# First tile alone through the first feed-forward up to its queries; second tile's second half and the halo rows placed among the attention units

## Chip, cores and metric

The kernel runs on the 8 cores of one Trainium2 chip, each core on its own 256 rows of the sequence and without exchange. The metric is the device time in microseconds (us) of the slowest core; the median of 3 runs before the change is 152.45 us.

## What is computed

`x` has 2048 rows of 256. Four blocks add to it, one after the other. Cut to what matters:

```python
x = x + xattn0(layernorm(x), ctx)          # gather of patches, one 256x256 product
x = x + ffn0(layernorm(x))                 # below
x = x + xattn1(ctx, layernorm(x), mask)    # 8 heads, 1601 keys, 256 values
x = x + ffn1(layernorm(x))                 # with a depthwise convolution over 3 rows

def ffn0(x):
    h = layernorm(x, ln1_g, ln1_b)
    h = bitlinear(h, w1, b1)               # rows rounded to 8 bits, weights to -1, 0, 1
    h = gelu(h)                            # 1024 wide
    h = layernorm(h, ln2_g, ln2_b)
    return bitlinear(h, w2, b2)
weight_quant: scale = 1 / mean(|w|); clip(round(w * scale), -1, 1)
```

The mask leaves only the last four key tiles (512 keys) alive; a flag in memory chooses that case at run time, and all that follows is of that case.

## The kernel before

A core holds its 256 rows as two tiles of 128 rows, called tile 0 and tile 1, and a third tile of 2 rows, the halo (the neighbours' rows, which the convolution needs). Every engine has one written-out list of instructions, and only semaphores tie the lists together: what stands in a list behind a waiting instruction waits too. The order of these lists is the subject of the change. PE is the matmul engine, ACT, DVE and POOL are the three elementwise engines.

**First feed-forward.** PE makes the hidden rows (L1263) of the three tiles; DVE takes them out of PSUM (`hidden`, L825), ACT applies gelu (`gelu`, L538) and later the squares for the variance (`centered`, L545). DVE then does `negative_mean` (L831), `gained` (L836), `variance2` (L841), POOL the reciprocal root (`rsqrt`, L366), DVE `normed` (L846) and the row maximum with the scale (`scaled2`, L854 to L673). ACT rounds (`rounded2`, L550), DVE writes bf16 (`quantized2`, L864), PE transposes eight chunks (`turned2`, L1273), ACT copies them out (L555), PE multiplies with the second weight (`down`, L1283), and DVE adds the residual (`second`, L870). For the halo POOL does the normalisation in its own three instructions (L408 to L412). The second weight W_1 is rounded on POOL (L384) and clipped on DVE in two instructions (`weight_clip(1)`, L754 and L756).

**Queries.** `row_norm`, a root on POOL, `queries` (L888) and `query_parts` (L896 to L903) on DVE split a tile's queries in bf16 parts; PE transposes them (L1290, L1294), ACT copies `QA` (L559), DVE copies `QB` (L908).

**Attention.** There are 17 units: 8 heads of tile 0, 8 of tile 1, and one of the halo, which stands at index `HALO_AT`. In pass u of its loop PE does `scores(u)` (L1366, L1368), transposes the weights of unit u-2 (L1384) and multiplies those of unit u-3 with V (L1403). DVE adds the mask and finds the minimum (L1066, called Sc below); ACT does exp of unit u (L593, called Ex) and then copies the transposed weights of unit u-1 out of PSUM (L602, called ET). Every engine has a list `between` of pieces that are put ahead of pass u:

```python
between = [(5, lambda: queries_turned(1)), (8, lambda: turned2(HALO))]        # ACT
between = [(2, lambda: pe.wait_ge(sem["wrec"], 4)),                           # PE
           (5, lambda: query_parts(1)), (7, lambda: turned2(HALO)), (10, lambda: down(HALO)), (12, halo_queries)]
```

**Weights of the last feed-forward.** ACT sums their absolute values (`weight_abs`, L471), PE sums over partitions (`weight_sum`, L1167), DVE makes the scale (`weight_scale`, L743 to L746, semaphore `wrec`), POOL rounds (L384), DVE clips. In the kernel before both `weight_abs` and `weight_sum(2, 2)` are ahead of the attention.

After the attention come the last rows' norms, the second feed-forward and the store.

## Time and profile before

| | |
|---|---|
| median of 3 runs | 152.45 us (152.39 to 152.89) |
| the profiled execution | 152.07 us, span 150.3 us on the slowest core |
| spans of the eight cores | 149.2 to 150.3 us |
| first hidden rows to first scores | 41.0 to 70.8 us |
| attention loop | 70.8 to 116.9 us |
| after the attention | 116.9 to 150.3 us |
| busy | PE 63%, DVE 66%, ACT 52%, POOL 28% |

Times inside the program are counted from the start of the span of core 0. A line of the timeline reads: start, length, engine, line, operation, output<-input, count, and in brackets how long the engine was idle before it and what ended that. "L1066" is a line of the kernel. Where one matmul of a pair is missing from the trace, its weight load (PEld) shows the start.

### The profile page before, as it was taken

Reading aid. Unit: us, or ns where it says so; the run is one execution under the profiler, and the core shown is the slowest. Engines: PE = TensorE matmul, PEld = TensorE weight load, DVE = VectorE, ACT = ScalarE, POOL = GpSimd, SP = SyncE. Lnnn points to the kernel's source line nnn. Section 1 sums busy time; section 2 is a strip of 40 time slices with the busy share of each in tenths; the row PEclk is TensorE's granted clock in tenths of the full one; section 3 lists DMA queues with packets and bytes.
Section 4 is the critical chain, followed back from the end, with each engine's and each line's share of the span. In section 5 each row is a group of like instructions: output and inputs, shape, how many; then the busy total and the mean of one; then the engine's idle time right before and its main releaser. Section 6 shows DMA issues by size and latency. Waiting matters only on the chain.

```text
span 150.3 us, 1869 instructions; the slowest of 8 cores (149.2 to 150.3 us)
## 1 busy us (share of the span) xinstructions
PE 94.9 (63%) x580; PEld 59.0 (39%) x586; DVE 98.7 (66%) x269; ACT 77.7 (52%) x140; POOL 42.8 (28%) x64
## 2 busy tenths in 40 slices
PE   0138579934494102565799999899999338635291
PEld 0125155433322102244156667574647135213270
DVE  0766525399789898558797464768471783989911
ACT  0006256269933997985257756455546104573640
POOL 6005913001198525965360000101000011651000
PEclk9999999965559955555559999999999955555558
DMA  3889436998996100000000000000000000000002
GB/s 86 164 153 186 104 136 153 245 209 246 386 278 236 37 0 0 0 0 7 0 0 0 0 7 0 0 0 0 4 0 0 0 0 0 0 2 0 0 11 79
DMA packets 7711, 10.25 MB, mean 68 GB/s; under 512 B 1408, under 2 KB 6272, under 8 KB 7696
## 3 DMA queue, kind: packets, MB, share of 16 engines
q1 hardware_dynamic: 5792, 8.54, 21.0%
q10 hardware_dynamic: 1712, 0.94, 3.2%
q0 software_dynamic: 192, 0.59, 1.0%
q8 instruction: 7, 0.11, 0.3%
q14 instruction: 8, 0.07, 0.2%
HBM read 9.81 MB, written 0.26 MB: 67 GB/s over the span
## 4 chain that ended last, share of the span: by engine, by line
PE 37%; DVE 29%; DMA 12%; POOL 8%; issue 8%; ACT 4%; DVEq 0%; PEldq 0%; POOLq 0%; ACTq 0%
PE banks L1403 11%; PE banks L1384 7%; DMA arena<-in_ctx,idx 5%; DMA Krow<-in_k 5%; PE banks L1368 4%; DVE arena L825 3%; PE banks L1366 3%; POOL rc L366 2%; PE banks L1464 2%; DVE arena L1091 2%; POOL arena L412 2%; DMA lens_i<-in_lens 2%; DVE W L754 2%; DVE arena L1083 2%; ACT arena L638 2%
## 5 line engine op out<-in xcount | busy, mean ns | idle before, releaser
L1066 DVE CUSTOM_DVE_ANT_0 arena<-banks,masktail 128x512 f32<-128x512 f32 (+1 forms) x17 | 11.7, 687 | 10.5 <-PE banks L1368 10.0
L1403 PE MATMUL banks<-arena,V 128*32 128x128 f32 x128 | 17.6, 283 | 0.0
L602 ACT ACTIVATE arena<-banks 128x512 f32<-128x512 f32 (+1 forms) x17 | 9.7, 572 | 14.1 <-PE banks L1384 14.1
L366 POOL TENSOR_TENSOR rc<-r,halfpow 128x1 f32<-128x1 f32 (+3 forms) x6 | 5.3, 880 | 38.5 <-DVE r L1035 16.6
L593 ACT ACTIVATE arena<-arena,mn 128x512 f32<-128x512 f32 (+1 forms) x17 | 12.2, 718 | 7.1 <-DVE mn L1066 7.1
L1403 PEld LDWEIGHTS banks<-arena,V 128*32 128x32 f32 x128 | 13.1, 113 | 3.2 <-issue 3.0
L1384 PE MATMUL banks<-ident,arena 128*128 128x128 f32 (+1 forms) x68 | 11.8, 299 | 0.3 <-PE banks L1399 0.3
L1384 PEld LDWEIGHTS banks<-ident,arena 128*128 128x128 f32 (+1 forms) x68 | 7.6, 149 | 5.4 <-ACT arena L593 3.9
L1368 PE MATMUL banks<-KB,QB 64*128 64x512 bf16 x16 | 7.1, 441 | 2.5 <-ACT QA L559 1.2
L384 POOL TENSOR_SCALAR staged<-staged,wrec 128x2048 f32<-128x2048 f32 x3 | 5.9, 1970 | 9.1 <-DVE wrec L745 9.1
L1273 PE MATMUL banks<-ident,q 128*128 128x128 bf16 (+1 forms) x24 | 2.4, 260 | 8.5 <-DVE q L864 8.5
L471 ACT ACTIVATE W<-staged 128x2048 bf16<-128x2048 f32 x4 | 7.6, 1894 | 0.0
L366 POOL TENSOR_TENSOR rp<-r,halfpow 128x1 f32<-128x1 f32 (+1 forms) x3 | 1.6, 541 | 20.0 <-DVE r L880 20.0
L482 ACT ACT_TABLE_LOAD x1 | 1.3, 1283 | 11.6 <-issue 11.6
L1444 PE MATMUL banks<-ident,arena 128*128 128x128 f32 x16 | 4.5, 434 | 4.1 <-ACT arena L635 4.1
L638 ACT ACTIVATE arena<-arena,convb,convw 128x256 f32<-128x256 f32 x8 | 4.7, 598 | 4.3 <-DVE arena L1083 4.1
L1283 PE MATMUL banks<-W,q2T 128*128 128x256 bf16 (+1 forms) x24 | 4.8, 365 | 2.4 <-ACT q2T L555 2.4
L538 ACT ACTIVATE arena<-arena 128x512 f32<-128x512 f32 (+1 forms) x6 | 3.7, 624 | 4.7 <-DVE arena L825 4.7
L369 POOL DMA_INDIRECT arena<-in_ctx,idx x3 | 3.1, 1038 | 9.9 <-DVE idx L716 9.3
L1273 PEld LDWEIGHTS banks<-ident,q 128*128 128x128 bf16 (+1 forms) x24 | 1.8, 124 | 9.3 <-DVE q L864 9.1
L1366 PE MATMUL banks<-KA,QA 128*128 128x512 bf16 x11 | 4.9, 448 | 0.8 <-issue 0.8
L1263 PE MATMUL banks<-W,q1T 128*128 128x512 bf16 (+1 forms) x11 | 4.6, 589 | 1.1 <-DVE wrec L745 1.1
(231 smaller groups left out, 252.7 us busy)
## 6 DMA issues: line engine op xcount, KB each, us to landing
staged<-in_w SPq DMA_DIRECT2D x4, 1024.0 KB, 16.5
Krow<-in_k SPq DMA_DIRECT2D x1, 512.0 KB, 7.5
...
```

The source lines that it names most:

```text
L366: g.tensor_tensor(out, var, halfpow[0:out.shape[0], 0:out.shape[1]], ALU.pow).then_inc(sem["rstd"], 1)
L384: g.tensor_scalar(Wst[i], Wst[i], wrec[:, i:i + 1], ROUND, ALU.mult, ALU.add).then_inc(sem["wround_last"], 1)
L471: A.activation(W16[i][:, :], Wst[i][:, :], ACT.Abs, accum_out=asum[:, i:i + 1]).then_inc(sem["wabs"], 1)
L593: A.activation(Ex[0:n, u % 2, :], Sc[0:n, u % 2, :], ACT.Exp, bias=mn[0:n, u:u + 1], scale=-1.0, accum_out=esum[0:n, u:u + 1]).then_inc(se ...
L602: A.activation(ET[:, i % 2, 0:b - a, 0:n], bank(4 + i % 2)[:, 0:(b - a) * P].rearrange("p (a n) -> p a n", n=P)[:, :, 0:n], ACT.Copy).then ...
L638: A.activation(cv0[:, c, :], hh[:, c, 1:1 + ROWS], ACT.Identity, bias=convb[:, c:c + 1], scale=convw[:, c, 1:2]).then_inc(sem["cv0"], 1)
L1066: V_.tensor_tensor_reduce(Sc[0:n, u % 2, a * P:b * P], bank(i % 2)[0:n, 0:(b - a) * P], mask[0:n, a * P:b * P], 1.0, 3.0e38, ALU.add, ALU. ...
L1283: last = M(psD[t][0:n, :], q2T[:, t, k, 0:n], w0bT[:, k, :], start=k == 0, stop=k == HK - 1)
L1366: M(o, QA[:, t, h, :], KA[:, h, :], start=True, stop=False)
L1368: last = M(o, QB[r, t, h // 2, :], KB[r, h // 2, :], start=False, stop=True)
L1384: last = TR(bank(4 + i % 2)[:, (j - a) * P:(j - a) * P + n], Ex[0:n, u % 2, j * P:(j + 1) * P], ident[0:n, 0:n])
L1403: last = M(o, v[:, h * DH:(h + 1) * DH], ET[:, i % 2, j - a, :], start=first, stop=final)
```

## The change

Tile 0 alone is taken from the hidden rows to its queries, and what belongs to tile 1 and the halo is put behind it or into the lists `between`. Banks are moved so that this fits, the first feed-forward's transposed rows q1T leave in one copy, the halo unit goes from index 13 to 15, and the clip of W_1 is split round `quantized2(0)`. The core of the diff:

```diff
-HALO_AT = 13
+HALO_AT = 15
...
+        Q2_BANK = (6, 6, 3)
+        WSUM_BANK = (0, 7, 3)
+        RSTD2, RSTD3 = (6, 7, 9), (8, 10, 11)
...
# POOL
+            rsqrt(RSTD2[0], rc2[:, 0:1], r2[:, 0:1])
             pool.wait_ge(ld["ld_mrow"], 16)
...
-            for t in range(TILES):
-                rsqrt(6 + t, rc2[:, t:t + 1], r2[:, t:t + 1])
+            rsqrt(RSTD2[1], rc2[:, 1:2], r2[:, 1:2])
+            rsqrt(RSTD3[0], rp3[:, 0:1], r3[:, 0:1])
+            rsqrt(RSTD2[HALO], rc2[0:2, HALO:NT], r2[0:2, HALO:NT])
...
# ACT
             gelu(0)
+            centered(0)
             gelu(1)
-            centered(0)
             keys_turned(2)
+            rounded2(0)
+            centered(1)
+            turned2(0)
+            keys_turned(3)
             gelu(2)
...
-            centered(1)
+            keys_turned(4)
+            keys_turned(5)
+            queries_turned(0)
             centered(2)
-            rounded2(0)
-            weight_abs(2)
-            turned2(0)
-            rounded2(1)
-            weight_abs(3)
-            turned2(1)
-            for g in range(3, KGROUPS):
-                keys_turned(g)
-            queries_turned(0)
...
-                between = [(5, lambda: queries_turned(1)), (8, lambda: turned2(HALO))]
+                between = [(2, lambda: rounded2(1)), (4, lambda: turned2(1)), (7, lambda: queries_turned(1)), (8, lambda: weight_abs(2)),
+                           (9, lambda: weight_abs(3)), (11, lambda: turned2(HALO))]
...
# DVE
             hidden(0)
-            weight_clip(1)
             hidden(1)
             negative_mean(0)
             gained(0)
+            variance2(0)
+            negative_mean(1)
+            normed(0)
+            scaled2(0)
+            weight_clip(1)
+            quantized2(0)
+            weight_clip_low(1)
             hidden(2)
...
+            variance2(1)
+            second(0)
+            row_norm(0, X2, "X2", 1, bn3, mv3, r3)
             negative_mean(2)
-            scaled2(0)
-            variance2(1)
+            queries(0)
+            query_parts(0)
+            queries_turned(0)
             gained(1)
             normed(1)
...
+                between = [(1, lambda: scaled2(1)), (2, lambda: variance2(HALO)), (3, lambda: quantized2(1)),
+                           (5, lambda: second(1)), (5, lambda: row_norm(1, X2, "X2", 2, bn3, mv3, r3)), (6, lambda: queries(1)), (6, lambda: query_parts(1)),
+                           (8, lambda: queries_turned(1)), (9, lambda: scaled2(HALO)), (10, lambda: weight_scale(2, 2)), (10, edge_weight), (10, lambda: quantized2(HALO)),
+                           (12, lambda: second(HALO)), (12, lambda: row_norm(HALO, X2, "X2", 3, bn3, mv3, r3)), (13, lambda: queries(HALO)), (14, halo_queries),
+                           (14, lambda: weight_clip(2)), (16, lambda: weight_clip(3))]
...
# PE
+            pe.wait_ge(sem["hp"], 4)
             turned2(0)
-            pe.wait_ge(sem["hp"], 2 * NT)
             pe.wait_ge(sem["Kab"], 2)
             down(0)
-            turned2(1)
-            down(1)
-            weight_sum(2, 2)
+            keys_turned(KGROUPS - 1)
...
+                def weight_sums():
+
+                    pe.wait_ge(sem["QB"], TILES)
+                    weight_sum(2, 2)
+                    pe.wait_ge(sem["wrec"], 4)
+
+                between = [(4, lambda: turned2(1)), (5, lambda: down(1)), (7, lambda: query_parts(1)), (10, weight_sums), (11, lambda: turned2(HALO)),
+                           (12, lambda: down(HALO)), (14, halo_queries)]
                 late = [(12, lambda: weighted_rows(0)), (19, halo_rows)]
```

The two sums over absolute weights on ACT, ahead of the attention, beside the roundings (L550) and copies (L555) of tiles 0 and 1, before:

```order
L550 ACTIVATE arena<-arena,roundcol,sc 128x1024 [waits sc2]
L471 ACTIVATE W_2,asum<-staged 128x2048 [waits ld_w2]
L555 ACTIVATE q2T<-banks 128x1024 [waits q2T_ps]
L550 ACTIVATE arena<-arena,roundcol,sc 128x1024 [waits sc2]
L471 ACTIVATE W_3,asum<-staged 128x2048 [waits ld_w3]
L555 ACTIVATE q2T<-banks 128x1024 [waits q2T_ps]
```

and now, among the attention's Ex (L589, of units 7 to 10) and ET (L598, of units 6 to 8):

```order
L557 ACTIVATE QA<-banks 128x1024 [waits Q_ps]
L589 ACTIVATE arena,esum<-arena,mn 128x512 [waits ET_ps,Sc]
L598 ACTIVATE arena<-banks 128x512 [waits pv_ps,ET_ps]
L472 ACTIVATE W_2,asum<-staged 128x2048 [waits ld_w2]
L589 ACTIVATE arena,esum<-arena,mn 128x512 [waits ET_ps,Sc]
L598 ACTIVATE arena<-banks 128x512 [waits pv_ps,ET_ps]
L472 ACTIVATE W_3,asum<-staged 128x2048 [waits ld_w3]
L589 ACTIVATE arena,esum<-arena,mn 128x512 [waits ET_ps,Sc]
L598 ACTIVATE arena<-banks 128x512 [waits pv_ps,ET_ps]
```

The copy of tile 1's QA (L557) stands ahead of Ex of unit 7, the two sums (L472) ahead of Ex of units 8 and 9.

On PE, from the end of the rows of tile 0 to the queries' transposes, before (L1273 `turned2`, L1283 `down`, of tiles 0 and 1, L1167 `weight_sum(2, 2)`):

```order
L1273 MATMUL banks<-ident,q 128x128 [waits q2]
L1273 MATMUL banks<-ident,q 128x128 x7
L1283 MATMUL banks<-W_1,q2T 128x256 [waits w16,q2T,Kab,hp]
L1283 MATMUL banks<-W_1,q2T 128x256 x7
L1273 MATMUL banks<-ident,q 128x128 [waits q2]
L1273 MATMUL banks<-ident,q 128x128 x7
L1283 MATMUL banks<-W_1,q2T 128x256 [waits q2T,w16]
L1283 MATMUL banks<-W_1,q2T 128x256 x7
L1167 MATMUL banks<-asum,ones 128x2 [waits wrec,wabs]
```

and now in the loop, the last rows of pass 9 and the first of pass 10 (L1408 V product of unit 6, L1371 and L1373 scores of unit 10, L1389 transposes of unit 8):

```order
L1408 MATMUL banks<-arena,V 32x128 [waits ET]
L1408 MATMUL banks<-arena,V 32x128 x3
L1167 MATMUL banks<-asum,ones 128x2 [waits wabs,wrec,QB]
L1371 MATMUL banks<-KA,QA 128x512 [waits QA,Sc,wrec]
L1373 MATMUL banks<-KB,QB 128x512 [waits QB]
L1389 MATMUL banks<-ident,arena 128x128 [waits ET,Ex]
```

The sum L1167 waits for `wabs` (ACT) between passes 9 and 10, and the first score of unit 10 waits for `wrec`, which DVE makes from that sum.

## Rows read from the trace of the kernel before

**Rows 1.** The page: busy tenths of PE, granted clock in tenths, 40 slices.

```profile
PE   0138579934494102565799999899999338635291
...
PEclk9999999965559955555559999999999955555558
```

**Rows 2.** Chain that ended last: start, length, what.

```profile
63.28 2.67 POOL arena L412
...
69.67 1.03 ACT QA L559
```

**Rows 3.** Timeline, DVE and POOL: start, length, what.

```profile
42.61 2.12 POOL L389 TENSOR_TENSOR arena<-arena 128x1024 bf16<-128x1024 f32 x1
...
43.21 2.61 DVE L754 TENSOR_SCALAR W<-staged 128x2048 bf16<-128x2048 f32 x1
...
47.36 3.07 POOL L399 TENSOR_TENSOR X1b<-X,row_d 128x256 f32<-128x256 f32 x3
...
48.31 1.54 DVE L836 SCALAR_TENSOR_TENSOR arena<-arena,nmean,row_h 128x1024 f32<-128x1024 f32 x1
...
88.61 1.22 DVE L754 TENSOR_SCALAR W<-staged 128x2048 bf16<-128x2048 f32 x1
```

**Rows 4.** Timeline, tile 0 from its rounding to the first Sc.

```profile
58.40 0.67 DVE L864 TENSOR_SCALAR q<-arena 128x1024 bf16<-128x1024 f32 x1
...
61.36 1.86 PE L1283 MATMUL banks<-W,q2T 128*128 128x256 bf16 x8 [1.21 <-ACT q2T L555]
...
63.68 0.47 DVE L870 SCALAR_TENSOR_TENSOR XB<-banks,dq,X1b 128x256 f32<-128x256 f32 x1
...
72.99 0.69 DVE L1066 CUSTOM_DVE_ANT_0 arena<-banks,masktail 128x512 f32<-128x512 f32 x1 [0.89 <-PE banks L1368]
```

**Rows 5.** Timeline, passes 8 and 9 at full clock, PE and ACT.

```profile
90.00 0.66 PE L1384 MATMUL banks<-ident,arena 128*128 128x128 f32 x4
...
90.58 1.06 PE L1403 MATMUL banks<-arena,V 128*32 128x128 f32 x8
...
92.21 0.66 PE L1384 MATMUL banks<-ident,arena 128*128 128x128 f32 x4
...
91.25 0.72 ACT L593 ACTIVATE arena<-arena,mn 128x512 f32<-128x512 f32 x1
...
92.91 0.60 ACT L602 ACTIVATE arena<-banks 128x512 f32<-128x512 f32 x1 [0.84 <-PE banks L1384]
```

**Rows 6.** Line L471, ns of one: least/median/most.

```profile
L471 ACT ACTIVATE W<-staged x4: 1893/1894/1897, 23.2 to 62.2; 128x2048 bf16<-128x2048 f32 x4
L471 ACT ACTIVATION_READ_ACCUMULATOR W<-staged x4: 185/186/188, 25.0 to 64.0; 128x1 f32 x4
```

**Rows 7.** Timeline, sum and scale of the second weight.

```profile
39.38 0.59 PE L1167 MATMUL banks<-asum,ones 128*128 128x1 f32 x2
...
40.33 0.16 DVE L745 RECIPROCAL wrec<-wmean 128x1 f32<-128x1 f32 x1
```

**Rows 8.** PE busy, clock: core 0, then core 6.

```profile
46.65:50.50 3.85, 0.00 (x0) 1.00 0.36 130
...
46.00:48.00 2.00, 0.10 (x4) 1.00 0.40 140
...
48.20:49.00 0.80, 0.00 (x0) 0.50 0.12 44
```

**Rows 9.** Stretch: PE, PEld, DVE, ACT, POOL busy, clock.

```profile
73.79:79.20 5.41, 5.41 (x19) 2.89 (x20) 5.14 (x13) 2.92 (x8) 2.51 (x2) 0.50 0.00 0
```

**Rows 10.** Timeline, scores of units 2 and 10, end of halo and loop.

```profile
73.79 0.58 PE L1366 MATMUL banks<-KA,QA 128*128 128x512 bf16 x1 [0.82 <-issue]
...
94.23 0.39 PE L1366 MATMUL banks<-KA,QA 128*128 128x512 bf16 x1
...
112.33 0.47 DVE L961 SCALAR_TENSOR_TENSOR arena<-banks,resum,c 16x256 f32<-16x256 f32 x1
...
115.86 1.06 PE L1403 MATMUL banks<-arena,V 128*32 128x128 f32 x8
```

More of the change, by code:

```diff
@@ L523, in _ @@
             keys_turned(0)
-            q1T_bank = (5, 6, 7)
-            for t in range(NT):
-                n = N_OF[t]
-                act.wait_ge(sem["q1T_ps"], t + 1)
-                A.activation(q1T[:, :, t * P:t * P + n], bank16(q1T_bank[t])[:, 0:DK * n].rearrange("p (k n) -> p k n", k=DK), ACT.Copy).then_inc(sem["q1T"], 1)
+            act.wait_ge(sem["q1T_ps"], NT)
+            A.activation(q1T[:, :, :], bank16(5)[:, 0:DK * COLS].rearrange("p (k n) -> p k n", k=DK), ACT.Copy).then_inc(sem["q1T"], 1)
             A.activation(warm[:, :], roundcol[:, :], ACT.Gelu).then_inc(sem["a_step"], 1)
@@ L554, in turned2 @@
                 act.wait_ge(sem["q2T_ps"], t + 1)
-                A.activation(q2T[:, t, :, 0:n], bank16(6)[:, 0:HK * n].rearrange("p (k n) -> p k n", k=HK), ACT.Copy).then_inc(sem["q2T"], 1)
+                A.activation(q2T[:, t, :, 0:n], bank16(Q2_BANK[t])[:, 0:HK * n].rearrange("p (k n) -> p k n", k=HK), ACT.Copy).then_inc(sem["q2T"], 1)
             def queries_turned(t):
@@ L995, in _, with edge_weight @@
             gained(0)
+            variance2(0)
[5 more added lines that the diff above has]
+            weight_clip_low(1)
             hidden(2)
-            negative_mean(1)
-            variance2(0)
-            normed(0)
+            variance2(1)
+            second(0)
+            row_norm(0, X2, "X2", 1, bn3, mv3, r3)
             negative_mean(2)
-            scaled2(0)
-            variance2(1)
+            queries(0)
+            query_parts(0)
+            queries_turned(0)
             gained(1)
             normed(1)
-            variance2(HALO)
-            quantized2(0)
-            scaled2(1)
-            quantized2(1)
-            second(0)
-            row_norm(0, X2, "X2", 1, bn3, mv3, r3)
-            queries(0)
-            query_parts(0)
-            weight_scale(2, 2)
-            settled()
-            dve.wait_ge(ld["ld_c2"], 16)
-            step(V_.tensor_scalar(wq4e[0:2, :], wq[0:2, 2:3], tab["edge"][0:2, :], None, ALU.mult))
-            queries_turned(0)
-            scaled2(HALO)
+            def edge_weight():
+                settled()
+                dve.wait_ge(ld["ld_c2"], 16)
+                step(V_.tensor_scalar(wq4e[0:2, :], wq[0:2, 2:3], tab["edge"][0:2, :], None, ALU.mult))
             def last_tiles():
@@ L1246, in _ @@
                 for k in range(DK):
-                    last = TR(bank16(q1T_bank[t])[:, k * n:(k + 1) * n], q1[0:n, t, k * P:(k + 1) * P], ident16[0:n, 0:n])
+                    last = TR(bank16(5)[:, k * COLS + t * P:k * COLS + t * P + n], q1[0:n, t, k * P:(k + 1) * P], ident16[0:n, 0:n])
                 last.then_inc(sem["q1T_ps"], 1)
@@ L1254, in _ @@
                 n = N_OF[t]
-                pe.wait_ge(sem["q1T"], (1, 2, 3)[t])
+                pe.wait_ge(sem["q1T"], 1)
                 if t == 0:
                     pe.wait_ge(sem["X1"], NT)
+                elif t == HALO:
                     pe.wait_ge(sem["wrec"], 2)
-                elif t == HALO:
                     pe.wait_ge(sem["Kab"], 1)
@@ L1264, in _ @@
                     last.then_inc(sem["up_ps"], 1)
-            for g in range(3, KGROUPS):
+            for g in range(3, KGROUPS - 1):
                 keys_turned(g)
@@ L1272, in turned2 @@
                 for k in range(HK):
-                    last = TR(bank16(6)[:, k * n:(k + 1) * n], q2[0:n, t % 2, k * P:(k + 1) * P], ident16[0:n, 0:n])
+                    last = TR(bank16(Q2_BANK[t])[:, k * n:(k + 1) * n], q2[0:n, t % 2, k * P:(k + 1) * P], ident16[0:n, 0:n])
                 last.then_inc(sem["q2T_ps"], 1)
@@ L1331, in attend @@
                 ng = len(cs)
-                between = [(2, lambda: pe.wait_ge(sem["wrec"], 4)),
-                           (5, lambda: query_parts(1)), (7, lambda: turned2(HALO)), (10, lambda: down(HALO)), (12, halo_queries)]
+                def weight_sums():
[4 more added lines that the diff above has]
+                           (12, lambda: down(HALO)), (14, halo_queries)]
                 late = [(12, lambda: weighted_rows(0)), (19, halo_rows)]
```

29 lines of the change are left out of this document (13 added, 16 removed).

## The prediction

> **What bounds the kernel now.** I read the page's slices first [rows 1]. PE works little in slices 12 to 17, from 45 to 68 us, and fully from slice 19 to 30, with the clock at its lower level, 1.2 GHz, until about 79 us and at 2.4 GHz from there to the end of the attention. So there are two stages: one chain of small steps on all engines ahead of the attention, and then a loop that PE fills. The chain of waits says what the first ends on [rows 2]: the halo's normalisation on POOL, 2.67 us for its last instruction alone, then tile 0's root, which stands behind it in POOL's list, and at last the copy of QA. The timeline of tile 0 gives the steps [rows 4]: its bf16 rows are there at 59.07, its residual starts at 63.68, Sc of unit 0 at 72.99. In the loop I read two passes at full clock [rows 5]: the transposes of one pass start at 90.00, those of the next at 92.21, so a unit costs PE 2.2 us. ACT needs 0.72 for Ex with 0.19 for its sum and 0.60 for ET, and has 0.7 to 0.8 left in each pass. From the scores of unit 2 at 73.79 to those of unit 10 at 94.23 are 20.4 us, and the loop ends at 116.9 [rows 10].
>
> **The head, step by step.** All times are of core 0. The hidden rows of tile 0 wait for one copy of q1T, not for `wrec`: 0.3 earlier. Without the clip between them the four L825 end at 44.75, the mean is there at 44.95, `gained(0)` ends at 46.2, the squares on ACT at 46.25, the root on POOL (0.56) at 47.05. `negative_mean(1)` stands ahead of `normed(0)` and waits for gelu(1), 47.7, so `normed(0)` runs from 47.95 to 49.45, the maximum and scale to 51.05. DVE then takes the first clip of W_1. It costs 1.22 alone and took 2.61 while POOL wrote the keys' low part [rows 3]: of 1.5 us side by side, DVE lost 1.4. Now POOL's X1b, 3.07 for three, has been pushed behind the root and the mask, to 48.75 to 51.8, so I take the clip to end at 53.0, not 52.4, and `quantized2(0)` at 53.75. Transposes 1.03, copy 1.0, product 1.86 [rows 4] and their gaps give the residual at 58.0; norm 1.33; the root comes at once, 60.0; the parts 2.0; transposes and QA 2.2. The scores of unit 0 can start at 64.3, 6.4 earlier. But `gained(1)` and `normed(1)`, 1.3 each, stand ahead of the loop on DVE, and its branch takes 0.9 as before. Sc of unit 0 starts at 67.5 for 72.99 [rows 4]: **5.5 us earlier**. Tile 1's work and the halo's on POOL no longer delay tile 0.
>
> At the clip a page is to be weighed. DVE's two-input `gained` took 1.54 beside X1b [rows 3] and 1.28 alone, and so I gave `normed(0)`, which has two inputs too and now runs beside POOL's mask, 0.2. The Trainium skill ("GPSIMD Engine Reference", section Specifications) says that GpSimd shares its SBUF interfaces with VectorE, in contention with instructions of two SBUF inputs. If that meant a full stop, as the clip shows it, the head would be some 1.1 us later; the row speaks against it.
>
> **Units 2 to 9.** Moved into the loop on PE: `turned2(1)`, 0.6 at full clock, and `down(1)`, 0.95 (half of the 1.86 of [rows 4]). On DVE `scaled2(1)` (1.7) is put before Sc of unit 1, `quantized2(1)` before unit 3, `second(1)` and its norm (1.4) before unit 5. Walked through pass by pass, PE waits 0.25 for Sc of unit 1, 0.3 for the bf16 rows of tile 1 (POOL's halo work, 6.2 us from 71.9 on, holds DVE there), 0.75 for the copy of q2T, since ACT first needs ET of unit 2, and 0.7 before unit 8, since QA of tile 1 is copied only after ET of unit 5 while its scores come one pass later. That is 2.0. PE loses two halo pieces here (0.7), and 0.5 goes in the slow first passes and rounding. The clock came back after 5.5 us of work without a gap [rows 9]; I take the same again, so it rises at 74 for 79.2, and the low stretch is as long as before. Scores of unit 2 at 68.3 and the end of pass 9 at 92.05 are 23.75 apart for 20.4: **+3.3**.
>
> **The sums over the weights.** This is the dearest part. `weight_abs` costs 1.89 + 0.19 [rows 6], 2.0 pipelined, and ahead of the loop it lay in ACT's idle time. Now two stand ahead of Ex of units 8 and 9. The first starts behind ET of unit 6 at 89.45 and ends at 91.45; Ex 8 and ET 7 take till 92.9; the second ends at 94.9. PE's list has `weight_sum` at the start of pass 10, which PE reaches at 92.05. It waits 2.9, then sum, scale and the way back, 0.9: from the start of L1167 to the end of the reciprocal it was 1.1 at the low clock [rows 7]. The scores of unit 10, and everything behind them on PE, start at 95.95: **+3.9**. The bounds: even with no backlog on ACT, ET of unit 7 ends 1.9 after the pass begins, the second sum 2.0 later, and the pass is 2.2 long [rows 5]: 1.75 + 0.9 = 2.7 at least; with a DVE that is busy when the sum arrives, 4.5.
>
> **The clock.** PE is idle through that wait but for one small sum. On core 6 the clock was high with 0.10 us of work in 2 us and at 0.5 right after; on core 0 it outlasted 3.85 us of idleness, and fell after one more burst of 0.64 us [rows 8]. So I expect it to fall in the wait or shortly after, on most cores, and to come back after 3.4 to 5.5 us of work. In that time PE runs at half its pace: a loss of 1.7 to 2.7, I take **+2.2**. Its bounds are 0 (it outlasts the wait) and 3.
>
> **Units 10 to 16.** The halo's transposes and product (0.7) now lie here. The halo at index 15 has its V product in the last pass but one; the two-row sum L1315 behind it needs DVE's L961, 0.47 with a reciprocal and the ways, 0.8 [rows 10], and PE waits for it with the last unit's product behind. Before, two more units lay between. Clips of W_2 and W_3 ahead of units 14 and 16 (1.9 each) are hidden by the halo's long scores, 1.9; without that cover PE would wait up to 1. **+1.5**. After the loop all stays.
>
> **The sum:** −5.5 + 3.3 + 3.9 + 2.2 + 1.5 = +5.4. The profiled execution took 152.07 us with a span of 150.3, 0.4 under the median 152.45. On the execution that gives 157.5, on the median 157.8. A measurement of this kernel can tell 0.3%, 0.46 us, from no change.
>
> **The rivals.**
> - *The clock holds* through the wait. For it: core 0's 3.85 us [rows 8]. The other terms stand: 152.45 + 3.2 = 155.6. 0.26.
> - *Faster.* PE finds the sums done at pass 10, and waits of units 2 to 9 vanish: ACT's 0.7 of idle time per pass would have to swallow the two sums, 4.0 us. It decides where ACT ends the second sum before PE ends pass 9, that is if ACT is 2.9 earlier there than I have it. Without the wait alone the sum is −5.5 + 3.3 + 1.5 = −0.7; with the 2.0 gone too, −2.7; I take the middle, −1.7: 150.8. Against it: list order forces ET of unit 7 ahead of the second sum. 0.12.
> - *No change*: the sums cost only their lower bound 2.7, the clock holds, and the 2.0 of small waits are not there: −5.5 + 1.3 + 2.7 + 1.5 = 0.0, 152.4. 0.05.
> - *DVE is fully stopped by POOL* in two-input instructions: `normed(0)` is 1.1 later, and so is the head: 158.9. In a sentence by itself: this is the rule of the Trainium skill named above, taken at its hardest. 0.05.
> - That the change does not do what it says has no chance: the order of the lists shows the moves.
>
> **Numbers.** Forecast 0.52, the clock's rival 0.26, faster 0.12, none 0.05, DVE's stop 0.05. Slower is 0.83, the same 0.05, faster 0.12. The range goes from 153.5, between the clock's rival with its bounds (−1.2 for the wait, −1 for the head) and no change (155.6 − 1.2 − 1.0 = 153.4), to 160.3: the forecast with clock 3 for 2.2, wait 4.5 for 3.9 and the head 1.1 later. Outside lie faster, no change and little else.
>
> **What would show it.** Right: Sc of unit 0 near 67.5; two L472 of 1.89 between Ex of units 7 and 9; PE idle for 3 to 4 us ahead of the scores of unit 10, released by ACT and then DVE; a granted clock of 0.5 for some us behind it; a gap of 0.8 on PE ahead of L1315. Wrong: a wait under 1.5 us at unit 10, a first Sc before 66 or after 69, or a loop from scores 2 to its end shorter than 45 us (it was 43.1, and my terms make it 54).

## The result, and the profile after

The changed kernel takes **159.68 us** (median of 4 runs, 159.02 to 160.11) against 152.42 for the kernel before on the same chip: a ratio of 1.046, with a 95% interval of 1.041 to 1.051. It is slower, by 7.0 us by the ratio and 7.3 by the medians; ratios and their intervals leave out the few executions in which the cores of one die ran slower at a lower clock. The profiled execution took 159.32, with a span of 157.6 on its slowest core, core 4; spans are 154.4 to 157.6.

The page of the profile, busy tenths and granted clock in 40 slices of 3.9 us, to set beside [rows 1]:

```profile
PE   0039589833950545497999838999999508644290
...
PEclk9999999997595555555599995569999995775558
```

With the slices counted from 0, the clock was at its upper level from slice 21 to the end of the attention before; now it is up for slices 20 to 23, falls for two and a half and comes back. PE's "38" in slices 23 and 24 holds the wait in which it falls. The timeline of core 4 shows where the time goes. First the head, answering to [rows 4]; columns as there:

```profile
43.73 1.28 DVE L836 SCALAR_TENSOR_TENSOR arena<-arena,nmean,row_h 128x1024 f32<-128x1024 f32 x1
...
46.36 1.28 DVE L846 SCALAR_TENSOR_TENSOR arena<-arena,rc,row_h 128x1024 f32<-128x1024 f32 x1
...
46.67 1.53 POOL L398 TENSOR_SCALAR masktail<-masktail,nbattn 128x512 f32<-128x512 f32 x1
...
49.30 1.35 DVE L750 TENSOR_SCALAR W<-staged 128x2048 bf16<-128x2048 f32 x1
50.58 1.20 DVE L864 TENSOR_SCALAR q<-arena 128x1024 bf16<-128x1024 f32 x1
...
65.84 0.69 DVE L1066 CUSTOM_DVE_ANT_0 arena<-banks,masktail 128x512 f32<-128x512 f32 x1 [1.17 <-issue]
```

Sc of unit 0 starts at 65.84 here, and at 64.5 to 65.8 on the eight cores (mean 65.4); before it was 71.6 to 73.0 (mean 72.1). The change gains 6.7 us up to there. Then units 2 to 9:

```profile
66.59 0.61 PE L1371 MATMUL banks<-KA,QA 128*128 128x512 bf16 x1 [2.05 <-DVE mn L1066]
...
70.83 2.34 POOL L413 TENSOR_TENSOR arena<-arena,row_h 2x1024 f32<-2x1024 f32 x1
...
71.27 2.46 DVE L864 TENSOR_SCALAR q<-arena 128x1024 bf16<-128x1024 f32 x1 [1.83 <-ACT arena L548]
...
73.25 2.68 POOL L415 TENSOR_TENSOR arena<-arena,row_h 2x1024 f32<-2x1024 f32 x1
...
73.65 0.68 DVE L1066 CUSTOM_DVE_ANT_0 arena<-banks,masktail 128x512 f32<-128x512 f32 x1
...
73.78 1.03 PE L1272 MATMUL banks<-ident,q 128*128 128x128 bf16 x8 [0.92 <-DVE q L864]
...
87.47 0.38 PE L1371 MATMUL banks<-KA,QA 128*128 128x512 bf16 x1 [0.70 <-ACT QA L557]
```

DVE's rounding of tile 1 took 2.46 us, not the 0.67 of tile 0 in [rows 4], and PE waited 0.92 for it. The clock rose at 78.2 us on this core, at 77.1 to 78.2 on three others, and at 71.7 to 72.7 on the remaining four; on those four the way from the scores of unit 2 to those of unit 9 takes 21.6 us, on the late ones 22.9. Then pass 10, answering to the scores of unit 10 in [rows 10]:

```profile
89.28 1.90 ACT L472 ACTIVATE W<-staged 128x2048 bf16<-128x2048 f32 x1
...
90.90 1.06 PE L1408 MATMUL banks<-arena,V 128*32 128x128 f32 x8
...
92.36 1.90 ACT L472 ACTIVATE W<-staged 128x2048 bf16<-128x2048 f32 x1
...
94.60 0.35 PE L1167 MATMUL banks<-asum,ones 128*128 128x2 f32 x2 [2.64 <-ACT W L472]
...
95.26 0.17 DVE L741 RECIPROCAL wrec<-wmean 128x2 f32<-128x2 f32 x1
...
95.48 0.61 PE L1371 MATMUL banks<-KA,QA 128*128 128x512 bf16 x1 [0.52 <-DVE wrec L741]
95.52 1.98 POOL L387 TENSOR_SCALAR staged<-staged,wrec 128x2048 f32<-128x2048 f32 x1 [3.82 <-DVE wrec L741]
...
95.66 2.38 DVE L864 TENSOR_SCALAR q<-arena 2x1024 bf16<-2x1024 f32 x1
```

PE has finished pass 9 at 91.96, and its next score starts at 95.48. Three stretches of the same core, the wait, what follows, and what follows that (busy times of the five engines, granted clock, DMA):

```profile
91.96:95.48 3.52, 0.35 (x2) 0.30 (x3) 0.38 (x3) 3.09 (x6) 0.00 (x0) 0.96 0.00 0
95.50:105.25 9.75, 9.60 (x43) 5.62 (x44) 4.24 (x7) 2.78 (x7) 1.98 (x1) 0.50 0.00 0
105.50:115.00 9.50, 9.50 (x56) 5.36 (x56) 8.98 (x24) 3.33 (x8) 3.06 (x3) 1.00 0.01 2
```

The clock outlasts most of the wait, falls at its end, and stays at 0.5 (1.2 GHz) for some 10 us in which PE is busy 9.60 of 9.75. It was so on seven cores; on core 3 it was low for 3.3 us only. From the scores of unit 10 to the end of the loop core 3 takes 26.17 us, the seven others 28.3 to 28.9; core 3, then core 4:

```profile
95.19:121.36 26.17, 25.17 (x154) 15.00 (x154) 19.32 (x48) 11.62 (x26) 5.02 (x4) 0.93 0.00 1
95.48:124.40 28.92, 27.93 (x154) 16.23 (x154) 19.34 (x48) 11.62 (x26) 5.04 (x4) 0.83 0.00 1
```

The end of the loop on core 4:

```profile
120.08 1.90 PE L1404 MATMUL banks<-V,arena 128*16 128x256 f32 x8
122.82 0.59 PE L1314 MATMUL banks<-arena,c 16*2 16x256 f32 x2 [0.84 <-DVE arena L961]
123.34 1.06 PE L1408 MATMUL banks<-arena,V 128*32 128x128 f32 x8
```

**The sum.** On core 0 before and core 4 after, the slowest of each: head −7.15, scores 2 to the end of pass 9 +5.0 (25.4 for 20.4), the wait +3.5, from scores 10 to the loop's end +6.2 (28.9 for 22.7): +7.55, where the spans differ by 7.3.

### The profile page after: what moved, and what is told of

It reads as the page before. It is cut to its first block, busy times and chain, and to the rows that moved or that the text cites. A ratio compares the mean times of both kernels' runs of the same rounds, so it can differ in the third digit from the quotient of the medians.

```text
span 157.6 us, 1873 instructions; the slowest of 8 cores (154.4 to 157.6 us)
## 1 busy us (share of the span) xinstructions
PE 102.1 (65%) x586; PEld 60.6 (38%) x586; DVE 100.4 (64%) x269; ACT 77.3 (49%) x138; POOL 42.0 (27%) x64
## 4 chain that ended last, share of the span: by engine, by line
PE 46%; DVE 32%; ACT 9%; issue 6%; POOL 3%; DMA 1%; DVEq 1%; PEldq 0%; ACTq 0%; POOLq 0%
PE banks L1408 10%; PE banks L1389 6%; PE banks L1192 4%; PE banks L1282 3%; PE banks L1373 3%; PE banks L1371 3%; DVE q L864 2%; PE banks L1262 2%; DVE arena L1091 2%; PE banks L1469 2%; DVE arena L846 2%; POOL arena L372 2%; DVE arena L1083 2%; ACT arena L634 2%; PE banks L1272 2%
## 5 line engine op out<-in xcount | busy, mean ns | idle before, releaser
L1408 PE MATMUL banks<-arena,V 128*32 128x128 f32 x128 | 20.2, 310 | 0.0
L589 ACT ACTIVATE arena<-arena,mn 128x512 f32<-128x512 f32 (+1 forms) x17 | 12.2, 719 | 12.3 <-DVE mn L1066 12.1
L598 ACT ACTIVATE arena<-banks 128x512 f32<-128x512 f32 (+1 forms) x17 | 9.7, 569 | 16.3 <-PE banks L1389 16.3
L1408 PEld LDWEIGHTS banks<-arena,V 128*32 128x32 f32 x128 | 14.5, 124 | 4.3 <-issue 3.4
L369 POOL TENSOR_TENSOR rc<-r,halfpow 128x1 f32<-128x1 f32 (+3 forms) x6 | 3.9, 656 | 41.0 <-DVE r L1033 15.4
L1389 PE MATMUL banks<-ident,arena 128*128 128x128 f32 (+1 forms) x68 | 13.2, 325 | 0.0
L1389 PEld LDWEIGHTS banks<-ident,arena 128*128 128x128 f32 (+1 forms) x68 | 8.5, 162 | 5.5 <-issue 4.1
L1371 PE MATMUL banks<-KA,QA 128*128 128x512 bf16 x16 | 7.7, 484 | 4.0 <-DVE mn L1066 2.1
L387 POOL TENSOR_SCALAR staged<-staged,wrec 128x2048 f32<-128x2048 f32 x3 | 5.9, 1975 | 9.9 <-DVE wrec L741 9.9
L1373 PE MATMUL banks<-KB,QB 64*128 64x512 bf16 x16 | 7.7, 482 | 0.0
L472 ACT ACTIVATE W<-staged 128x2048 bf16<-128x2048 f32 x4 | 7.6, 1898 | 0.0
L864 DVE TENSOR_SCALAR q<-arena 128x1024 bf16<-128x1024 f32 (+1 forms) x3 | 6.0, 2011 | 1.8 <-ACT arena L548 1.8
L870 DVE SCALAR_TENSOR_TENSOR XB<-banks,dq,X1b 128x256 f32<-128x256 f32 (+1 forms) x3 | 1.4, 480 | 9.0 <-PE banks L1282 9.0
L1192 PE MATMUL banks<-arena 128*128 128x256 f32 (+1 forms) x12 | 5.6, 644 | 0.8 <-ACT arena L503 0.8
L1282 PE MATMUL banks<-W,q2T 128*128 128x256 bf16 (+1 forms) x24 | 4.8, 366 | 1.2 <-ACT q2T L553 1.2
```

Source lines behind the costliest of these rows:

```text
L472: A.activation(W16[i][:, :], Wst[i][:, :], ACT.Abs, accum_out=asum[:, i:i + 1]).then_inc(sem["wabs"], 1)
L589: A.activation(Ex[0:n, u % 2, :], Sc[0:n, u % 2, :], ACT.Exp, bias=mn[0:n, u:u + 1], scale=-1.0, accum_out=esum[0:n, u:u + 1]).then_inc(se ...
L598: A.activation(ET[:, i % 2, 0:b - a, 0:n], bank(4 + i % 2)[:, 0:(b - a) * P].rearrange("p (a n) -> p a n", n=P)[:, :, 0:n], ACT.Copy).then ...
L864: V_.tensor_scalar(q2[0:n, t % 2, :], t2[0:n, t % 2, :], ROUND, None, ALU.subtract).then_inc(sem["q2"], 1)
L1192: M(psX[t][0:n, :], zT0[:, k, cols[t]], WinT[:, k, :], start=k == 0, stop=False)
L1282: last = M(psD[t][0:n, :], q2T[:, t, k, 0:n], w0bT[:, k, :], start=k == 0, stop=k == HK - 1)
```

## The experiments

All ratios are to the kernel before, run on the same chip. The chip is not the same for all experiments: where two experiments are compared, the first figure is from their medians and the second from their ratios.

**The weight sums alone.** The kernel before, with `weight_abs`, `weight_sum` and `weight_scale` moved into the loop as the change has them, and nothing else of it but the bank, POOL's rounding of the two weights and the later clips that go with them:

```diff
-            weight_abs(2)
...
-            weight_abs(3)
...
-                between = [(5, lambda: queries_turned(1)), (8, lambda: turned2(HALO))]
+                between = [(5, lambda: queries_turned(1)), (8, lambda: turned2(HALO)), (8, lambda: weight_abs(2)), (9, lambda: weight_abs(3))]
...
-            weight_sum(2, 2)
+                def weight_sums():
...
+                    weight_sum(2, 2)
+                    pe.wait_ge(sem["wrec"], 4)
```

> The kernel before with one part of the change: the two sums over absolute weights go to ACT ahead of Ex of units 8 and 9, PE's sum to pass 10 with its wait for the scale, and rounding and clips of the last two weights behind them. Tile 1's work and the halo stay as before. Theory W (the wait at pass 10, and a clock that falls in it and stays low for about 10 us as in the changed kernel): PE idle about 3.7 us ahead of the scores of unit 10, then about 10 us at clock 0.5, 152.4 + 3.7 + 4.5 = 160.6. Theory V (the wait costs its 3.7 and the clock little): 156 to 157.5. Theory T (the loss of the change is tile 1's work in the loop, and the sums are hidden by ACT's idle time): under 154.

Measured: 159.13 us, 1.046 (1.038 to 1.054): +6.6 us, 7.0 by the ratio. The sums by themselves cost about what the whole change loses. Theory W had 160.6; the clock was low for 3.4 us on three cores and for 6.6 to 6.9 on five, and not for 10.

**The change without the sums in the loop.** The two sums on ACT go ahead of the attention; the rest stays, PE's sum in pass 10 too:

```diff
+            weight_abs(2)
             keys_turned(4)
...
             centered(2)
+            weight_abs(3)
...
-                between = [(2, lambda: rounded2(1)), (4, lambda: turned2(1)), (7, lambda: queries_turned(1)), (8, lambda: weight_abs(2)),
-                           (9, lambda: weight_abs(3)), (11, lambda: turned2(HALO))]
+                between = [(2, lambda: rounded2(1)), (4, lambda: turned2(1)), (7, lambda: queries_turned(1)),
+                           (11, lambda: turned2(HALO))]
```

> The changed kernel with ACT's two sums over absolute weights ahead of the attention, in ACT's idle time (behind the load of exp's table, and behind the halo's squares); PE and DVE as in the changed kernel. Theory W: PE's idle time at pass 10 shrinks from 3.5 to about 1 us (the way to DVE and back), the clock stays high, 159.7 - 2.6 - 5 = 152; scores of unit 0 at most 0.3 later. Theory V: 157. Theory T: 157 or more, since passes 2 to 9 and 11 on stay as they are.

Measured: 154.04, 1.013 (1.005 to 1.020). It gains 5.6 on the change (5.1 by the ratios), and the clock no longer falls in the loop on any core, so the sums are the dearest part. Sc of unit 0 starts at 65.4 on the mean, as in the change: ahead of the loop the sums delay nothing there. But it is not the 152 that I expected: a loss of 1.5 to 1.9 us is left that the sums don't explain.

**The wait elsewhere.** ACT's sums stay at units 8 and 9; PE's sum goes to pass 12, its wait for `wrec` to pass 14, DVE's scale to unit 12:

```diff
-                           (8, lambda: queries_turned(1)), (9, lambda: scaled2(HALO)), (10, lambda: weight_scale(2, 2)), (10, edge_weight), (10, lambda: quantized2(HALO)),
+                           (8, lambda: queries_turned(1)), (9, lambda: scaled2(HALO)), (10, lambda: quantized2(HALO)),
+                           (12, lambda: second(HALO)), (12, lambda: row_norm(HALO, X2, "X2", 3, bn3, mv3, r3)), (12, lambda: weight_scale(2, 2)), (12, edge_weight), (13, lambda: queries(HALO)), (14, halo_queries),
...
-                    pe.wait_ge(sem["wrec"], 4)
...
+                           (12, lambda: down(HALO)), (12, weight_sums), (14, lambda: pe.wait_ge(sem["wrec"], 4)), (14, halo_queries)]
```

> The changed kernel with ACT's sums where they are (ahead of Ex of units 8 and 9), but PE's sum two passes later, DVE's scale ahead of unit 12 and PE's wait for the scale ahead of pass 14. It tells whether ACT's load in itself costs anything. Theory W: no wait of over 1 us at pass 10, PE waits there at most 1 us for ET or Ex, clock stays high, 151 to 152.5. Rival A (ACT's 4 us are too much for the loop wherever PE's sum is): PE waits 2 us or more in passes 9 to 11 and the time is 156 or more.

Measured: 156.03, 1.023 (1.013 to 1.033): a miss, some 4 us above what I expected. The time is rival A's, but not its cause: pass 10 did lose its wait (9 to 10 took 2.2 us). A new one came in pass 14. The timeline of core 0 of this kernel, DVE, POOL and PE:

```profile
98.17 1.98 POOL L387 TENSOR_SCALAR staged<-staged,wrec 128x2048 f32<-128x2048 f32 x1 [8.06 <-DVE wrec L741]
...
100.64 1.96 POOL L387 TENSOR_SCALAR staged<-staged,wrec 128x2048 f32<-128x2048 f32 x1
...
100.86 1.89 DVE L888 TENSOR_SCALAR arena<-XB,mv,rq 2x256 f32<-2x256 f32 x1
...
102.85 0.25 PE L1300 MATMUL banks<-ident,arena 2*128 2x2 f32 x2 [1.53 <-issue]
```

The halo's centred rows, a DVE instruction that took 0.40 in the kernel before, took 1.89: it ends 0.15 after POOL's rounding. PE waits 1.53 on every core for what follows from it, and on five of the eight the clock fell again for some 3 us.

**The price of the clock.** The change with 14 matmuls without a use put ahead of PE's sum, so that PE works through the wait:

```diff
                     pe.wait_ge(sem["QB"], TILES)
+                    for k in range(14):
+                        M(bank(2), ident16[:, :], KA[:, k % HEADS, :], start=True, stop=True)
                     weight_sum(2, 2)
```

> The changed kernel with 14 matmuls of 128x512 bf16 into a free bank ahead of the sum in pass 10 (work that nobody reads), about 3.0 us at full clock, so that PE is busy while ACT does its sums. The wait itself stays, 3.5 us. It measures what the clock's fall costs. Theory W: clock stays at 1.0 from its rise to the end of the loop, 159.7 - 4.5 = 155 (154.5 to 156). Theory V (the clock's fall costs little): 159 to 160.

Measured: 156.74, 1.030 (1.020 to 1.039). Scores 10 start at 95.63 on core 4, as in the change (95.48), and yet the kernel is 2.9 us faster (2.5 by the ratios). The timeline, then a stretch behind it and the whole way from the scores of unit 10 to the end of the loop, with the clock:

```profile
91.80 3.19 PE L1336 MATMUL banks<-KA,ident 128*128 128x512 bf16 x14
94.83 0.28 PE L1167 MATMUL banks<-asum,ones 128*128 128x2 f32 x2
95.63 0.39 PE L1373 MATMUL banks<-KA,QA 128*128 128x512 bf16 x1 [0.52 <-DVE wrec L741]
```

```profile
97.00:110.00 13.00, 12.17 (x86) 7.81 (x86) 10.73 (x27) 5.99 (x14) 3.70 (x4) 1.00 0.00 1
95.63:120.46 24.83, 23.15 (x152) 14.26 (x154) 19.25 (x48) 11.62 (x26) 5.03 (x4) 1.00 0.00 1
```

The wait stands and the clock stays up, on all eight cores: its fall costs 2.5 to 2.9 us of the kernel's time, and the bare wait is the 2.7 (2.6 by the ratios) between this kernel and the one with the sums ahead. In the stretch itself the fall costs more: 28.92 on core 4 of the change against 24.83 here, 4.1 us. PE was busy 27.93 for 23.15, so 4.8 more by its slower pace, and 0.7 of that was taken out of PE's small waits. On core 3, where the clock was low for 3.3 us, it costs 1.3. The kernel with the wait filled comes to its pass 10 later, by 0.6 us on the mean of the cores (L1167), which takes back a part.

**Where the rest is lost.** Four kernels start from the one with the sums ahead (154.04). The first puts PE's wait for `wrec` one pass later:

```diff
-                    pe.wait_ge(sem["wrec"], 4)
...
+                between = [(4, lambda: turned2(1)), (5, lambda: down(1)), (7, lambda: query_parts(1)), (10, weight_sums), (11, lambda: pe.wait_ge(sem["wrec"], 4)), (11, lambda: turned2(HALO)),
```

> The second experiment's kernel (sums ahead of the attention), and PE's wait for the scale moved from pass 10 to pass 11, so that the way PE, DVE, PE lies beside pass 10. Theory: PE's remaining idle time of 0.9 ahead of the scores of unit 10 goes, 154.0 - 0.9 = 153.1. Rival (that time is slack, ACT or DVE is late behind it anyway): 154.0.

Measured: 154.95, 1.019 (1.011 to 1.026). No gain. The wait ahead of unit 10 went (pass 9 to 10 took 2.45 us for 3.1), but pass 10 to 11 grew from 2.9 to 3.6, since PE met the next wait in its place, 1.08 for 0.33: DVE's rounding of the halo rows, 2.38 us beside POOL's rounding of the weights. On PE of core 4:

```profile
97.56 0.33 PE L1274 MATMUL banks<-ident,q 2*128 2x2 bf16 x8 [1.08 <-DVE q L866]
```

The second starts the halo's normalisation on POOL later, behind DVE's rounding of tile 1:

```diff
-                between = [(1, lambda: scaled2(1)), (2, lambda: variance2(HALO)), (3, lambda: quantized2(1)),
+                between = [(1, lambda: scaled2(1)), (3, lambda: quantized2(1)), (4, lambda: variance2(HALO)),
```

> The second experiment's kernel, and the halo's variance on DVE goes from ahead of unit 2 to ahead of unit 4, behind the rounding of tile 1, so that POOL's halo instructions start later. Theory P (POOL's two-input instructions hold DVE's rounding L864, 2.46 us for 0.67): L864 takes 0.67 to 0.8, Sc of unit 3 is 1.7 earlier, PE's wait of 0.9 ahead of the transposes of tile 1 goes, and the time falls by 0.9 to 1.5, 152.5 to 153.1. Rival (PE at the low clock is what bounds these passes): L864 short but 153.7 to 154.2.

Measured: 152.26, 0.999 (0.995 to 1.003): 1.8 us gained (2.1 by the ratios) by moving one instruction of 0.14 us. DVE and POOL on core 4:

```profile
71.07 0.69 DVE L866 TENSOR_SCALAR q<-arena 128x1024 bf16<-128x1024 f32 x1 [1.89 <-ACT arena L548]
...
72.28 0.14 DVE L843 TENSOR_SCALAR r<-gvar 2x1 f32<-2x1 f32 x1
...
74.42 2.34 POOL L413 TENSOR_TENSOR arena<-arena,row_h 2x1024 f32<-2x1024 f32 x1
```

With POOL idle the same instruction takes 0.69 for 2.46. The clock rose at 72 to 75 us on all cores; without the move it rose at 72.7 on one core and at 76.4 to 80 on seven. The way from the scores of unit 2 to those of unit 9 took 21.1 to 21.6 us here, 22.9 to 23.8 on those seven, and 21.6 on the one with the early rise. So most of the gain came by the earlier rise, and at most 0.5 by the shorter rounding alone.

The third puts the halo's row sum behind the last V product:

```diff
-                late = [(12, lambda: weighted_rows(0)), (19, halo_rows)]
+                late = [(12, lambda: weighted_rows(0))]
...
                 attend(nkt, kt0)
+                halo_rows()
```

(On DVE, `weighted(1)` goes ahead of `halo_third()`.)

> The second experiment's kernel, and the sum over the halo's rows on PE goes behind the last unit's V product; DVE copies the weighted values of tile 1 ahead of the halo's third residual. Theory: PE's wait of 0.84 for DVE in the last pass goes, the rest of the chain to the last rows stays: 154.0 - 0.8 = 153.2. Rival (the DVE work moved behind is on the path too): 153.8 to 154.

Measured: 153.13, 1.005 (1.001 to 1.008): 0.9 less (1.2 by the ratios), as expected, though the two intervals overlap. The traces bear it out: from PE's scores of unit 15 to the first transposes behind the loop (L1309) core 4 takes 8.0 us for 9.1. The wait of 0.8 was on the path.

The fourth (called e8 below) has all three moves, and ACT's copies of q2T and QA of tile 1 stand behind Ex of units 3 and 6, ahead of ET of units 2 and 5, instead of ahead of Ex of units 4 and 7. Of its diff, the lists of ACT:

```diff
-                between = [(2, lambda: rounded2(1)), (4, lambda: turned2(1)), (7, lambda: queries_turned(1)), (8, lambda: weight_abs(2)),
-                           (9, lambda: weight_abs(3)), (11, lambda: turned2(HALO))]
+                between = [(2, lambda: rounded2(1)), (11, lambda: turned2(HALO))]
+                inner = [(3, lambda: turned2(1)), (6, lambda: queries_turned(1))]
```

> All four moves on the changed kernel: sums ahead of the attention, PE's wait for the scale a pass later, the halo's variance later, the halo's row sum last; and ACT's two copies of tile 1 (q2T, QA) ahead of ET of units 2 and 5 instead of behind it. Theory: the terms add, 154.0 - 0.9 - 1.0 - 0.8 - 0.7 = 150.6, 1% under the kernel before, so that the head's gain of 6 us is partly kept. Rival (with every wait gone PE's moved work and the low clock still hold it): 152 to 153, no faster than before.

Measured: 151.11, 0.992 (0.989 to 0.996): 0.8% faster than the kernel before, half a microsecond short of my sum. One move more gives the kernel called e9 (in its expectation and those behind it TensorE is PE, VectorE is DVE and GpSimd is POOL), the halo's rounding on DVE ahead of the scale of the weights:

```diff
-                           (8, lambda: queries_turned(1)), (9, lambda: scaled2(HALO)), (10, lambda: weight_scale(2, 2)), (10, edge_weight), (10, lambda: quantized2(HALO)),
+                           (8, lambda: queries_turned(1)), (9, lambda: scaled2(HALO)), (10, lambda: quantized2(HALO)), (10, lambda: weight_scale(2, 2)), (10, edge_weight),
```

> The version of e8_all_together with one move more: VectorE rounds the halo's normalized rows (quantized2 of the halo) ahead of its scale of tile 2's weights in unit 10, so that GpSimd's rounding does not lie beside it. Theory: the rounding takes 0.7 to 0.8 us instead of 2.38, TensorE no longer waits 1.08 us for it, pass 10 to 11 is 2.9 us instead of 3.6, and the time is 150.4 us, 0.7 below e8's 151.1. Rival: the scale that now comes later holds GpSimd's own rounding of tile 2, whose wait takes the place: 151.1.

Measured: **149.99**, 0.988 (0.982 to 0.993), the fastest of the study: 1.1 us less than the one before it, 0.75 by the ratios, whose intervals overlap. Core 4:

```profile
88.97 0.68 DVE L870 TENSOR_SCALAR q<-arena 2x1024 bf16<-2x1024 f32 x1
...
90.08 1.97 POOL L387 TENSOR_SCALAR staged<-staged,wrec 128x2048 f32<-128x2048 f32 x1 [1.15 <-DVE wrec L747]
```

The rounding is 0.68 for 2.38, PE's wait for it is gone, and pass 10 to 11 takes 2.85 on this core for 3.64.

**A clock that comes back earlier.** e10 is e9 with five matmuls without a use ahead of the scores of unit 2:

```diff
+                def fill():
+                    for k in range(5):
+                        M(bank(2), ident16[:, :], KA[:, k, :], start=True, stop=True)
-                between = [(4, lambda: turned2(1)), ...
+                between = [(2, fill), (4, lambda: turned2(1)), ...
```

> e9 with five matmuls of 128x512 without a use (into bank 2, overwritten later) ahead of the scores of unit 2, where TensorE otherwise waits 1.8 to 2.1 us for VectorE's row mean. Theory: the wait is what keeps the granted clock low in units 2 to 4; it rises some 3 us earlier than at 72 to 75.5 us and the time falls by up to 1.5 us, to 149. Rival: the clock rises where it rose, and the time is e9's, or up to 0.5 above where the filling outlasts the wait.

Measured: 151.22, 0.989 (0.984 to 0.994), against 0.988 without the filling: no gain. The first half of the theory held, the clock rose at 66 to 70 us and not at 72.7 to 75. But nothing came of it: unit 7 started at 82.3 on core 4, where it had started at 82.5, since tile 1's queries were not there:

```profile
78.92 0.54 POOL L369 TENSOR_TENSOR rp<-r,halfpow 128x1 f32<-128x1 f32 x1
...
79.49 0.15 DVE L892 TENSOR_SCALAR rq<-rp 128x1 f32<-128x1 f32 x1 [2.14 <-POOL rp L369]
...
81.53 0.62 PE L1295 MATMUL banks<-ident,QPa 128*128 128x128 bf16 x8 [1.92 <-DVE QPa L906]
```

On five cores the clock fell behind that wait, for 3.3 to 3.5 us. Their loops end at 113.2 to 115.8 us, those of the three others at 112.5 to 112.7, and without the filling they end at 112.6 to 113.5.

**The root of tile 1 first.** So I put that root ahead of the halo's normalisation on POOL, without (e11) and with the filling (e12):

```diff
-        RSTD2, RSTD3 = (6, 7, 9), (8, 10, 11)
+        RSTD2, RSTD3 = (6, 7, 10), (8, 9, 11)
...
# POOL
             rsqrt(RSTD3[0], rp3[:, 0:1], r3[:, 0:1])
+            rsqrt(RSTD3[1], rp3[:, 1:2], r3[:, 1:2])
             rsqrt(RSTD2[HALO], rc2[0:2, HALO:NT], r2[0:2, HALO:NT])
...
-            rsqrt(RSTD3[1], rp3[:, 1:2], r3[:, 1:2])
...
# DVE
-                between = [(1, lambda: scaled2(1)), (3, lambda: quantized2(1)), (4, lambda: variance2(HALO)),
+                between = [(1, lambda: scaled2(1)), (3, lambda: quantized2(1)), 
-                           (5, lambda: second(1)), (5, lambda: row_norm(1, X2, "X2", 2, bn3, mv3, r3)), (6, lambda: queries(1)), (6, lambda: query_parts(1)),
+                           (5, lambda: second(1)), (5, lambda: row_norm(1, X2, "X2", 2, bn3, mv3, r3)), (6, lambda: variance2(HALO)), (6, lambda: queries(1)), (6, lambda: query_parts(1)),
```

> The version of e9_halo_round_first with the halo's normalisation on GpSimd put behind the root for tile 1's queries (VectorE's variance of the halo ahead of queries(1) in unit 6, instead of ahead of unit 4). Theory: in e9 GpSimd's halo instructions end at 79.1 us on core 4 where the root of tile 1 could start at 78.6, so tile 1's queries come 0.4 to 0.5 us earlier, unit 7 too, and the time is 149.6 us against 150.0: near what can be told apart. Rival: the halo's work now lies beside VectorE's casts of the queries (L902 to L909, 0.3 to 0.43 us each, two of them writing bf16 from one input as the rounding does, which took 2.4 instead of 0.7): then these take up to 1.5 us longer and the time is 150.5 to 151.

> e11 with the five matmuls without a use ahead of unit 2, as in e10. In e10 the clock rose at 66 to 70 us instead of 73 to 75, but TensorE then waited 1.9 to 2.8 us ahead of unit 7 for tile 1's queries, whose root stood behind the halo's normalisation on GpSimd (74.18 to 78.92 on core 4), and the clock fell again on five of eight cores. Theory: with the root first that wait shrinks by some 2 us, the clock falls on no core, and the time is 148.5 to 149.3 us. Rival: the wait for the queries was TensorE's product of tile 1 and VectorE's own chain; then unit 7 comes where it came and the time is e10's, 150 to 151.

Measured: 156.4, 1.027 (1.022 to 1.032), and 155.89, 1.026 (1.021 to 1.031): 6.0 and 5.6 us slower, by the ratios, than the same kernels with the old order. The rival of the first was right in kind and far too small in size. Core 0 of the first:

```profile
79.38 0.43 DVE L902 CAST QPa<-arena 128x512 bf16<-128x512 f32 x1
79.84 1.30 DVE L904 TENSOR_TENSOR qrest<-arena,QPa 128x256 f32<-128x256 f32 x1
81.18 2.45 DVE L906 CAST QPa<-qrest 128x512 bf16<-128x512 f32 x1
83.55 2.42 DVE L907 CAST QPb<-arena 128x256 bf16<-128x256 f32 x1
...
79.53 1.34 POOL L412 TENSOR_SCALAR arena<-arena,nmean,rc 2x1024 f32<-2x1024 f32 x1
80.95 2.39 POOL L414 TENSOR_TENSOR arena<-arena,row_h 2x1024 f32<-2x1024 f32 x1
83.42 2.40 POOL L416 TENSOR_TENSOR arena<-arena,row_h 2x1024 f32<-2x1024 f32 x1
...
83.68 0.87 PE L1295 MATMUL banks<-ident,QPa 128*128 128x128 bf16 x8 [2.67 <-DVE QPa L906]
86.36 0.61 PE L1299 MATMUL banks<-ident,QPb 128*128 128x128 bf16 x4 [1.81 <-DVE QPb L909]
```

The three DVE instructions that take 0.43, 0.43 and 0.29 with POOL idle took 1.30, 2.45 and 2.42, about as long as the POOL instructions beside them. PE waited 2.67 and 1.81 us, and the clock fell on all eight cores of both kernels, for 3.3 us on one core of each and for 6.5 to 7 on the others.

## Why the prediction was right, and where its sizes were not

My terms beside what core 4 shows against core 0 before:

| term | forecast | measured |
|---|---|---|
| head | −5.5 | −7.15 |
| scores 2 to the end of pass 9 | +3.3 | +5.0 |
| wait for the sums | +3.9 | +3.5 |
| clock behind it | +2.2 | +4.1 |
| units 10 to 16 | +1.5 | +2.1 |
| sum | +5.4 | +7.55 |

The loop from scores 2 to its end took 57.8 us, where my terms made it 54. So the loop lost 3.8 more than I had forecast and the head gained 1.65 more: the two errors go against each other, and that the time came within 2 us of 157.8 owes something to it.

**The direction and the dearest part: right.** The largest term on the other side was to be the wait for the sums with the clock behind it, 3.9 + 2.2. The kernel with the sums alone shows 6.6 to 7.0, and filling the wait splits the change's loss here into 2.7 for the wait and 2.5 to 2.9 for the clock. Of my rivals, "the clock holds", "no change" and "faster" fell with the result and these runs. On the path itself PE stood 3.5 us at pass 10 (I had 3.9): the second sum ended at 94.26, as I had it (94.9) less 0.6.

**The head: too small a gain, 6.7 on the mean of the cores for 5.5.** On core 4 Sc came 1.7 earlier than I had it. The end of `gained(0)` came 1.2 earlier, at 45.0 for 46.2. From there to the end of `quantized2(0)` it took 6.8 us, where my steps made 7.55: 0.4 less ahead of `normed(0)`, 0.2 less in it, and 0.2 less in clip and rounding together. What lies behind gave 0.3 back. The clip of W_1 alone took 1.35, where I had 1.95, but the stop of 0.7 by POOL's X1b that I had given it was there: 0.13 of it fell on the clip and 0.53 on the rounding behind it (1.20 for 0.67). I had said that a first Sc before 66 would show me wrong; it came at 64.5 to 65.8 on the eight cores, and this term is the one it refutes.

**Units 2 to 9: +5.0 for +3.3.** I put PE's wait for tile 1's bf16 rows at 0.3, and it was 0.92, since L864 took 2.46. And I let the clock rise at 74, 5.7 us after scores 2; on this core it rose at 78.2, 11.6 us after them. On the four cores where it rose at 72 in spite of the wait, the stretch is 1.3 shorter, and my +3.3 is near. Moving POOL's halo work out of the way brought both back, the rise to 72 to 75 on all cores, and 1.8 to 2.1 us of time. Of the other small steps, 0.70 ahead of unit 8 for QA was there as worked out; the 0.75 for the copy of q2T was not (PE stood under 0.1 us ahead of L1282).

**The clock's fall: +2.2, measured 2.5 to 2.9 on the kernel's time and 4.1 in the stretch on core 4.** On the kernel's time the price was near and inside my bounds (0 to 3); in the stretch it was above them on seven cores (3.5 to 4.1), since the length was wrong: I expected 3.4 to 5.5 us of low clock, and it was 10. The 5.5 is [rows 9]; no row of mine shows the 3.4. Halved pace over 10 us would lose 5; PE's busy time grew by 4.8, and its waits in that stretch shrank from 1.7 us to 1.0.

**Units 10 to 16: +1.5, and too small.** The stretch grew by 6.2 in all, and with the clock up by 2.1 (24.83 for 22.7). The halo's pieces that now lie here take 0.7 of that as worked out, the wait ahead of L1314 0.84 as worked out (0.9 to 1.2 when it was taken away). The step that was missing is PE's wait for the halo's rounding, 2.38 us beside POOL's rounding of W_2. In the change PE, at its lower clock, does not reach that wait; with the clock up it is 0.33, and 1.08 once PE's wait for the scale is moved. Some 0.3 us of the 2.1 stays unexplained.

**The misreading behind three of these.** I read [rows 3] as "a one-input instruction is stopped, a two-input one nearly not", because `gained` took 1.54 beside X1b for 1.28. The durations of X1b, which I had not split, say otherwise. Line L399 of the kernel before:

```profile
L399 POOL TENSOR_TENSOR X1b<-X,row_d x3: 721/724/1698, 47.4 to 48.7; 128x256 f32<-128x256 f32 x2, 2x256 f32<-2x256 f32 x1
```

The last of the three, on 2 rows, took 1.70 for 0.72: started at 48.7, it ended 0.55 after `gained` did. So there it was POOL that was stopped; `gained` had only lost 0.26 to the piece before it. In the change the same is seen at the mask: L398, started at 46.67 behind L846, ends at 48.20, 0.56 after L846's end at 47.64. Where POOL started first, DVE was stopped instead: L864 ends 0.56 after L413 (73.73 and 73.17), the halo's L864 0.54 after L387, L906 and L907 (in the kernel with tile 1's root first) 0.29 and 0.15 after L414 and L416. Between these instructions what decides is who starts first: the other waits for its end, and ends 0.15 to 0.56 after it, which is 0.1 to 0.25 less than its own time.

The Trainium skill ("SBUF — State Buffer", section SBUF: two separate sides) puts it so: the pair of ports that VectorE (DVE) and GpSimd (POOL) share is an exclusive lock held for the whole instruction, and the one that starts later fully blocks; of DVE it names the instructions in a 2-port mode and those with two inputs in SBUF. These rows agree with that.

Not every instruction of DVE takes part: Sc, whose scores come from PSUM, took 0.68 beside L415, and the row maximum L854 took 1.22 beside L398 and X1b, both as long as with POOL idle (0.69 and 1.20 to 1.22).

My fourth rival took the lock at its hardest on the wrong side: `normed(0)` had started first and took 1.28, so the head was not later for it. That rival's time, 158.9, lies nearer to the measured 159.7 than my 157.8 does, by luck.
